# Routing rows placed tile by tile with 16-column products, a folded router product and a new order of the returned rows

**Profiler page.** The page is one execution under the profiler, slowest core; times in us unless marked ns, Lnnn a source line. Parts: engine busy times, 40 slices in busy tenths (PEclk is TensorE's granted clock), DMA queues, the critical chain, the costliest instruction groups (busy, mean ns, idle before and its releaser), DMA issues. The chain is left out here.

```text
span 1601.0 us, 36034 instructions
## 1 busy us (share of the span) xinstructions
PE 1279.8 (80%) x9368; PEld 1119.3 (70%) x9369; DVE 995.3 (62%) x2956; ACT 862.9 (54%) x2779; POOL 938.5 (59%) x973
## 2 busy tenths in 40 slices
PE   5724999999999945798888766913999999999934
PEld 4712999999999934455555445911999999999934
DVE  4699444444444446699999997699444444444456
ACT  4645555555555555544444323836555556555554
POOL 4301677777776622698888655501677777776622
PEclk8855999999999977799999997955999999999977
DMA  6510111111111152000000000200111111111165
GB/s 180 181 50 10 43 45 45 43 45 45 43 45 45 39 156 68 1 1 0 0 0 0 1 1 14 93 0 6 42 45 45 45 46 45 45 46 45 40 187 140
DMA packets 83287, 78.88 MB, mean 49 GB/s; under 512 B 11425, under 2 KB 72481, under 8 KB 82849
## 3 DMA queue, kind: packets, MB, share of 16 engines
q1 hardware_dynamic: 65824, 42.04, 9.0%
q0 software_dynamic: 17408, 36.24, 7.7%
HBM read 47.28 MB, written 30.97 MB: 49 GB/s over the span
## 5 line engine op out<-in xcount | busy, mean ns | idle before, releaser
L1021 DVE TENSOR_TENSOR act_t<-silu,psum 128x512 f32<-128x512 f32 x272 | 186.6, 686 | 289.7 <-ACT silu L601 289.0
L742 POOL DMA_INDIRECT out_dram<-slot_out,scatter_now x272 | 269.5, 991 | 165.9 <-DVE slot_out L1026 77.8
L735 POOL DMA_INDIRECT slot_h<-h_dram,gather_now x272 | 273.8, 1007 | 87.7 <-issue 66.6
L408 PE MATMUL psum<-slot_ht,ln 128*128 128x128 f32 x2176 | 298.9, 281 | 17.3 <-DVE ln L1002 13.0
L408 PEld LDWEIGHTS psum<-slot_ht,ln 128*128 128x128 f32 x2176 | 265.6, 192 | 33.6 <-DVE ln L1002 32.9
L411 PE MATMUL psum<-slot_ht,ln_t 128*128 128x128 f32 x2176 | 289.1, 276 | 0.0
L419 PE MATMUL psum<-w_down,act_t 128*128 x2176 | 287.6, 275 | 1.3 <-DVE act_t L1021 1.3
L411 PEld LDWEIGHTS psum<-slot_ht,ln_t 128*128 128x128 f32 x2176 | 266.5, 193 | 0.0
L419 PEld LDWEIGHTS psum<-w_down,act_t 128*128 128x128 f32 x2176 | 264.8, 192 | 1.6 <-issue 1.6
L601 ACT ACTIVATE silu<-psum 128x512 f32<-128x512 f32 x272 | 161.7, 594 | 177.4 <-PE psum L411 177.4
L1002 DVE COPY ln<-w_gate 128x512 f32 x272 | 115.1, 424 | 132.1 <-PE psum L411 126.1
(11 more groups left out here) (182 smaller groups left out, 2121.4 us busy)
## 6 DMA issues: line engine op xcount, KB each, us to landing
wide<-out_dram SPq DMA_DIRECT2D x64, 264.0 KB, 3.2
h_dram<-h SPq DMA_DIRECT2D x32, 256.0 KB, 2.3
slot_h<-h_dram,gather_now POOLq DMA_INDIRECT x272, 2.5
out_dram<-slot_out,scatter_now POOLq DMA_INDIRECT x272, 2.3
out_x<-x SPq DMA_DIRECT2D x16, 256.0 KB, 2.8
w_gate<-in_wg SPq DMA_DIRECT2D x1, 2048.0 KB, 8.0
w_up<-in_wu SPq DMA_DIRECT2D x1, 2048.0 KB, 12.5
w_down<-in_wd SPq DMA_DIRECT2D x1, 2048.0 KB, 16.9
```

The source lines that it names most:

```text
L408: pe.matmul(psum[:, 1 + u % 2, c * P:(c + 1) * P], gate_now[:, u % 2, c * P:(c + 1) * P], slot_ht[:, u % 2, :], start=True, stop=True)
L735: pool.indirect_dma_start(out=slot_h[:, u % 4, :], out_offset=None, in_=h_dram[:, :], in_offset=bass.IndirectOffsetOnAxis(ap=gather_now[:, ...
L742: pool.indirect_dma_start(out=out_dram[:, :], out_offset=bass.IndirectOffsetOnAxis(ap=scatter_now[:, u:u + 1], axis=0), in_=slot_out[:, u ...
L1021: dve.tensor_tensor(act_t[:, u % 2, :], silu[:, u % 2, :], psum[:, 3 + u % 2, :], ALU.mult).then_inc(act_done, 1)
```

**Timings so far.**

| | us |
|---|---|
| median of 3 runs | 1607.69 |
| lowest, highest | 1592.56, 1608.76 |
| the profiled execution | 1602.89 |
| span of its profile | 1601.0 |
| busy: TensorE, VectorE, ScalarE, GpSimd | 1279.8, 995.3, 862.9, 938.5 |

**Computes.**

```python
def _layernorm(x, axis=-1, eps=1e-05):
    ...
def _L0_ffn_ref(s, W_in, in_norm_w, Wr, expert_bias, Wg, Wu, Wd, enorm_w, out_norm_w, W_out):
    def rmsnorm(x, w):
        return x * jax.lax.rsqrt(jnp.mean(x * x, axis=-1, keepdims=True) + EPS) * w
    x = s.reshape(B * T, -1)
    h = rmsnorm(x @ W_in.T, in_norm_w)
    logits = h @ Wr.T
    _, idx = jax.lax.top_k(logits + expert_bias, TOP_K)        # 2 of 8 experts
    sel = jnp.take_along_axis(logits, idx, axis=-1)
    g_topk = jax.nn.softmax(sel, axis=-1)
    gates = jnp.zeros_like(logits).at[jnp.arange(N)[:, None], idx].set(g_topk)
    out = jnp.zeros_like(h)
    for e in range(Wg.shape[0]):
        gate = jax.nn.silu(h @ Wg[e].T)
        up = h @ Wu[e].T
        oe = rmsnorm(gate * up @ Wd[e].T, enorm_w[e])
        out = out + gates[:, e:e + 1] * oe
    s_hat = rmsnorm(out, out_norm_w) @ W_out.T
...
x = x + 0.5 * _L0_ffn_ref(_layernorm(x, axis=-1), ...)
x = x + _L0_attn_ref(_layernorm(x, axis=-1), ...)
x = x + 0.5 * _L0_ffn_ref(_layernorm(x, axis=-1), ...)
```

**Patch.** The input stage no longer subtracts the mean and divides by the deviation: the mean's removal is folded into W_in once (w_all), the router's weights are multiplied into eight more columns of the same matrix, and the deviation enters only as an epsilon under the root; the second transposition and the router's own products are gone. The two experts are found by a maximum with a priority mark, twice, in place of all pairwise comparisons. Slots of an expert are filled tile by tile. One one-hot operation now serves eight pairs, each pair's product has 16 columns (8 experts, and the current or the next slot tile of each), and eight more products with selection matrices bring these parts into the 136 slot tiles. Rows of out_dram are ordered by tile and then by choice. In the return stage the steps of VectorE and ScalarE are listed in another order, with the reciprocal as a step of its own. Removed functions that stand in the kernel above are left out here.

```diff
...
-PAIR_QUADS = TOP * TILES // 4
-PART_PAIRS = 16
-PARTS = TOP * TILES // PART_PAIRS
+PARTS = 8
+PART_TILES = TILES // PARTS
+SIDES = 2
...
-                        rows = out_dram[bass.ds((i * QUAD + w * TILES) * P, QUAD * P), :]
-                        sp.dma_start(back[:, u, w, :, :], rows.rearrange("(k p) m -> p k m", p=P)
+                        rows = out_dram[bass.ds(i * (QUAD * TOP * P), QUAD * TOP * P), :].rearrange("(k w p) m -> p w k m", w=TOP, p=P)
+                        sp.dma_start(back[:, u, w, :, :], rows[:, w, :, :]
...
+                def turn_x(i, u):
+                    if layer == 0 and i in X_PIECES:
+                        pe.wait_ge(x_loaded[X_PIECES.index(i)], 16)
+                    wait(pe, x_t_ready, off + i - 1)
                     for k in range(QUAD):
-                        last = pe.transpose(psum[:, u, k * P:(k + 1) * P], ln[:, u, k, :], ident[:, :])
-                    last.then_inc(ln_turned, 1)
+                        last = pe.transpose(psum[:, u, k * P:(k + 1) * P], x[:, i * QUAD + k, :], ident[:, :])
+                    last.then_inc(x_turned, 1)
                 def product_in(i, u):
-                    pe.wait_ge(ln_t_ready, off + i + 1)
+                    if layer == 0 and i == 0:
+                        pe.wait_ge(folded, 6)
+                    pe.wait_ge(x_t_ready, off + i + 1)
                     wait(pe, h_scaled, off + i - 1)
                     for k in range(QUAD):
-                        last = pe.matmul(psum[:, 2 + u, k * P:(k + 1) * P], ln_t[:, u, k * P:(k + 1) * P], w_in[:, :],
+                        a = (k % 2) * WIDE_IN
+                        last = pe.matmul(psum[:, 2 + 2 * u + k // 2, a:a + WIDE_IN], ln_t[:, u, k * P:(k + 1) * P], w_all[:, :],
                                          start=True, stop=True)
                     last.then_inc(h_product, 1)
-                def turn_h(i, u):
-                    pe.wait_ge(h_scaled, off + i + 1)
-                    wait(pe, h_t_ready, off + i - 1)
+                if layer == 0:
+                    pe.matmul(psum[:, 6, 0:P], ones[:, :], w_in[:, :], start=True, stop=True).then_inc(folded, 1)
+                    pe.wait_ge(folded, 2)
+                    pe.transpose(psum[:, 7, 0:P], w_all[:, 0:P], ident[:, :]).then_inc(folded, 1)
+                    pe.wait_ge(folded, 4)
+                    pe.matmul(psum[:, 6, 0:EXPERTS], w_turned[:, :], wr[:, :], start=True, stop=True).then_inc(folded, 1)
+                for t in range(GROUPS + 1):
+                    if t < GROUPS:
+                        turn_x(t, t % 2)
+                    if t >= 1:
+                        product_in(t - 1, (t - 1) % 2)
+                end_stage(pe, stage)
...
+                pe.wait_ge(picked_ready, layer + 1)
+                picks = picked_half[:, :, :].rearrange("p t e -> p (t e)")
+                pe.matmul(psum[:, 1, :], ones_half[:, :], picks, start=True, stop=True)
+                pe.matmul(psum[:, 0, :], before_half[:, :], picks, start=True, stop=True).then_inc(picks_counted, 1)
+                def place(j):
+                    pe.wait_ge(hot_ready, layer * GROUPS + j + 1)
                     for k in range(QUAD):
...
+                        t = j * QUAD + k
+                        a = (t % 32) * SIDES * EXPERTS
+                        for w in range(TOP):
+                            last = pe.matmul(psum[:, 2 + t // 32, a:a + SIDES * EXPERTS], hot_place[:, j % 2, w, k, :],
+                                             marked_rows[:, w, t, :, :].rearrange("p b e -> p (b e)"), start=w == 0, stop=w == TOP - 1)
+                    last.then_inc(hot_used, 1)
+                pe.wait_ge(rows_marked, layer + 1)
+                turns(GROUPS, [(0, place)])
+                pe.wait_ge(based_doubled, layer + 1)
+                for g in range(PARTS):
+                    last = pe.matmul(psum[:, 6, g:g + 1], based_twice[:, g * PART_TILES:(g + 1) * PART_TILES, :, :].rearrange("p t b e -> p (t b e)"),
+                                     ident[:, 0:1], start=True, stop=True)
+                last.then_inc(base_turned, 1)
+                for b in range(2):
+                    pe.wait_ge(parts_scaled, 2 * layer + b + 1)
                     for k in range(QUAD):
...
+                        last = pe.transpose(psum[:, 4 + b, k * P:(k + 1) * P], parts_now[:, (b * QUAD + k) * P:(b * QUAD + k + 1) * P], ident[:, :])
+                    last.then_inc(parts_turned, 1)
+                pe.wait_ge(selects_made, layer + 1)
+                for g in range(PARTS):
+                    if g % QUAD == 0:
+                        pe.wait_ge(parts_kept, 2 * layer + g // QUAD + 1)
+                    last = pe.matmul(psum[:, 7, 0:SLOT_TILES], parts_t[:, g * P:(g + 1) * P], selects[:, g, :],
+                                     start=g == 0, stop=g == PARTS - 1)
+                last.then_inc(rows_placed, 1)
...
+                def keep_x_t(i, u):
+                    act_e.wait_ge(x_turned, off + i + 1)
                     wait(act_e, h_product, off + i - 1)
-                    act_e.activation(ln_t[:, u, :], psum[:, u, :], ACT.Copy).then_inc(ln_t_ready, 1)
+                    act_e.activation(ln_t[:, u, :], psum[:, u, :], ACT.Copy).then_inc(x_t_ready, 1)
                 def square_h(i, u):
                     act_e.wait_ge(h_product, off + i + 1)
-                    wait(act_e, h_scaled, off + i - 1)
+                    wait(act_e, with_eps, off + i - 1)
                     for k in range(QUAD):
-                        last = act_e.activation(squares[:, u, k, :], psum[:, 2 + u, k * P:(k + 1) * P], ACT.Square,
+                        a = (k % 2) * WIDE_IN
+                        last = act_e.activation(squares[:, u, k, :], psum[:, 2 + 2 * u + k // 2, a:a + P], ACT.Square,
                                                 accum_out=sumsq[:, u, k:k + 1])
                     last.then_inc(sumsq_done, 1)
...
+                def root(i, u):
+                    act_e.wait_ge(with_eps, off + i + 1)
+                    wait(act_e, rrms_done, off + i - 1)
+                    act_e.activation(rms[:, u, :], mean_sq[:, u, :], ACT.Sqrt).then_inc(rms_ready, 1)
                 load_table(ACT.Sqrt)
-                staggered(act_e, GROUPS, 2, [(3, keep_ln_t), (6, keep_h_t), (4, square_h), (0, root_variance)])
+                staggered(act_e, GROUPS, 2, [(0, keep_x_t), (2, root), (1, square_h)])
...
+                base = base_int[:, 0, :, :].bitcast(F32)
+                act_e.wait_ge(tiles_based, layer + 1)
+                act_e.activation(based_twice[:, :, 0, :], base, ACT.Copy)
+                act_e.activation(based_twice[:, :, 1, :], base, ACT.Identity, bias=one_tile[:, 0:1]).then_inc(based_doubled, 1)
+                for b in range(2):
+                    act_e.wait_ge(parts_turned, 2 * layer + b + 1)
+                    act_e.activation(parts_t[:, b * 4 * P:(b + 1) * 4 * P], psum[:, 4 + b, :], ACT.Copy).then_inc(parts_kept, 1)
...
-                staggered(act_e, GROUPS, BACK, [(3, keep_mix_t), (2, square_mix), (0, root_back)])
+                staggered(act_e, GROUPS, BACK, [(0, root_back), (3, keep_mix_t), (2, square_mix)])
...
+                def fold():
+                    dve.wait_ge(folded, 1)
+                    dve.scalar_tensor_tensor(out=w_all[:, 0:P], in0=psum[:, 6, 0:P], scalar=-1.0 / P, in1=w_in[:, :],
+                                             op0=ALU.mult, op1=ALU.add).then_inc(folded, 1)
+                    dve.wait_ge(folded, 3)
+                    dve.tensor_scalar(w_turned[:, :], psum[:, 7, 0:P], in_norm[:, 0:1], None, ALU.mult).then_inc(folded, 1)
+                    dve.wait_ge(folded, 5)
+                    dve.tensor_copy(w_all[:, P:WIDE_IN], psum[:, 6, 0:EXPERTS]).then_inc(folded, 1)
+                def statistics(i):
+                    u = i % 2
+                    if layer == 0 and i in X_PIECES:
                         dve.wait_ge(x_loaded[X_PIECES.index(i)], 16)
-                    wait(dve, normed, off + i - 1)
                     for k in range(QUAD):
-                        last = dve.bn_stats(stats[:, u, k, :], x[:, bass.ds(i * QUAD + k, 1), :].rearrange("p a m -> p (a m)"))
+                        last = dve.bn_stats(stats[:, u, k, :], x[:, i * QUAD + k, :])
                     last.then_inc(bn_done, 1)
-                    wait_apart(dve, bn_done, off + i + 1, passed)
+                    dve.wait_ge(bn_done, off + i + 1)
                     for k in range(QUAD):
                         last = dve.bn_aggr(mean_var[:, u, k, :], stats[:, u, k, :])
                     last.then_inc(stats_done, 1)
...
+                    dve.wait_ge(stats_done, off + i + 1)
+                    dve.tensor_scalar(eps_here[:, i % 4, :], mean_var[:, u, :, 1], RMS_EPS, RMS_EPS * LN_EPS, ALU.mult, ALU.add).then_inc(added_eps, 1)
+                def add_eps(i):
+                    u = i % 2
+                    dve.wait_ge(sumsq_done, off + i + 1)
```

(129 more changed lines are left out.)

165 lines of the change are left out of this document (47 added, 118 removed).

**Estimate beforehand.** The prediction took VectorE alone to bound the routing stage, where the change acts most. Only routing's 42 us entered the sum, 1607.7 - 42 = 1566 us, range 1547 to 1584.

**After the run.** Run time went down by 4.1%.

The changed kernel takes 1538.22 us (median of 4 runs, 1534.34 to 1540.92), the kernel before 1605.97 us in the same comparison. The ratio is 0.9592, 95% interval 0.9534 to 0.965: faster by about 68 us, where 42 were forecast. The forecast range, 1547 to 1584 us, does not hold the time.

A forecast was written before the change was run, and what follows sets the result against it.

The forecast's parts named there:

- routing: Routing stage of both expert layers: VectorE alone sets the end; 78 us falls to about 56, 21 less per layer, 42 in both.
- choosing, one-hots and end: Parts of routing on VectorE: choosing and numbering about 25 us, 3 less; one-hots about 19, 19 less; end about 11, no gain.
- at 2.9 us a turn now, 2.8 then, no gain: Input stage: VectorE's short loop takes about 2.8 us per group against 2.9 now, so 0 saved, within 6 us per layer.
- this shorter drain: End of the input stage: a shorter drain is the most that is saved, 0, within 6 us per layer.
- again near 4.1 us a turn: Return stage: VectorE's 1.15 us wait for GpSimd goes, but the reciprocal waits for ScalarE's squares; turn near 4.1 us, no gain.
- The slot stage and attention stay: Slot and attention stages: unchanged by the change, so no term in the sum.
- the two stages priced at nothing: Input and return stages: input saving 0, within 6 us per layer; return no gain, its turn again near 4.1 us.

**Why the prediction was wrong: it sized routing nearly right and missed the drain and the turn.**

**Main cause, right in kind and a little small.** The prediction said that VectorE alone bounds the routing stage and that the change shortens it from 78 to about 56 us, 21 us per layer, 42 in all. It fell from 77.8 and 75.8 us to 53.3 and 52.6, 47.6 us in all. With everything else of the change kept and the routing of before put back, the routing stages took 77.8 and 75.8 us again, and the kernel 1588.7 us in place of 1538.2: about 50 of the 68 us saved are the routing. Inside it the prediction had 25, 19 and 11 us for choosing, one-hots and end; in the first layer they are 23.4, 18.2 and 11.8, against 28.7, 39.8 and 9.2 before. The one-hots are therefore the main cause, 21.6 us of the 24.4 in that layer. Choosing gave 5.3 and the end cost 2.6; no run changed these two alone.

**What makes the one-hots cheap is what is no longer built.** A one-hot matrix has a single 1 in each row, here at the pair's place within its slot tile (place matrix, 128 columns) or at its slot tile (row matrix, 136 columns). Before, VectorE made 96 row matrices besides 112 place matrices, and ScalarE made the rest beside it; this took 39.8 us. With one wide operation per eight pairs split into eight small ones VectorE still needed only 20.9 us for all 128 place matrices, against 18.2. Dropping the row matrices, whose work went into 16-column operands made by a few wide operations, gives 39.8 - 20.9 = 18.9 us in the first layer, the wide form another 2.7.

**A step that failed: the input stage "at 2.9 us a turn now, 2.8 then, no gain".** It gained 3.6 and 7.5 us, 11.1 in all. The 2.9 is a window of 46 us within the second layer's stage, divided by 16; the stage ran 54.9 us. From first to last statistics, 15 turns, VectorE took 38.6 us before and 40.9 after, so the turn was 2.6 us and is 2.7: it grew. The gain is the drain behind the last statistics, 16.3 us before and 6.5 after, since the last result comes two turns behind its statistics and no longer eight. In the first layer the drain fell from 15.2 to 6.8 us, but the statistics begin 3.1 us later, behind the folding of the weights, and the turns took 1.7 us more. The prediction named this shorter drain, put it at 0 in its sum and at 6 us per layer at most. With the old input stage put back, the input stages took 4.9 and 7.8 us more, with drains of 16.8 and 16.4 us.

**A step that failed: the return stage "again near 4.1 us a turn".** The structure was right: VectorE's wait of 1.15 us for GpSimd vanished and one for ScalarE's root, 1.07 us, took its place. The size was off: ScalarE's part, from its first step behind the mix to the end of the root, is 2.3 us, 556.9 to 559.2, where 2.6 had been put, and the rest beside the mix of 1.14 us is 0.2 us, where the sum had left 0.4; the turn is 3.66 us, against 4.08 before. From first to last scaling, 15 turns took 5.5 us less (58.1 to 52.6), part of it because the scaling now stands ahead of the mix; the tail took 2.6 to 2.9 us more. So each layer gained 2.5 to 2.9 us, 5.4 in all. With the old order of steps and the new order of rows the two return stages took 4.7 and 2.5 us more and the 1.15 us waits were back.

**"The slot stage and attention stay": their work did, their times moved without the change.** The slot stages differ by -6.6 and +1.2 us, attention by +7.7, which nearly cancel, 2.3 us in sum; that they do is luck. The slot stages do not follow the new order of rows: with slots filled in the old order they took 411.3 and 413.7 us, and a stage of 419.0 us turned up in a kernel with the new order. Nor is the -6.6 us a gain: in that first slot stage of the kernel before, 417.65 us, the turn of four slot tiles is 12.0 us, and TensorE's products wait some 0.4 us per turn for VectorE's copy of the gate weights, as in the stage of 419.0 us; in the second one, with the same code, the turn is 11.8 us and this wait all but absent. Attention follows from when VectorE's division meets GpSimd, as told below. What sets off the longer slot stage was not settled.

The sum of the parts is 47.6 + 11.1 + 5.4 + 5.4 - 7.7 = 61.8 us between the two profiled executions, against 42 forecast: 5.6 us from routing, 16.5 from the two stages priced at nothing, and -2.3 from the slot and attention stages. The 6 us left to the medians is the scatter of the executions. What put the time outside the range are three terms of the sum. The two stages priced at nothing alone would bring 1566 us down to 1549.5, just inside it; with the 5.6 us by which routing was taken too small it is 1543.9 us, below it. The rest, down to 1538.2 us, is scatter and the stages that the change does not touch.

**What to carry to other kernels.**

Before pricing a stage, find its true first and last instruction, and price its turns and its drain apart: a pipeline of 16 turns with results eight turns late spent 16 of 55 us on draining. When a matrix is built only to route values, count what VectorE writes, not how many operations write it: leaving out the 136-wide half saved 19 us, merging eight operations into one about 3. And when a reordered loop swaps one wait for another, add up the new chain from durations of that stage; 0.4 us per turn (4.08 against 3.66) decided here between nothing and 5.4 us over two layers. Last, a stage whose code is untouched can differ by 8 us between two executions: read it in several of them before its difference is put down to a change.

**What the hardware showed beyond that.**

**VectorE blocked by GpSimd, and a loop with two speeds.** In attention VectorE divides (att, both operands in on-chip memory) while GpSimd multiplies (kv). The two met as follows in the changed kernel's timeline of all engines:

```profile
700.30 0.28 DVE L1159 TENSOR_TENSOR att<-intra,recip_den 128x128 f32<-128x128 f32 x1
...
700.34 2.26 POOL L774 TENSOR_TENSOR kv<-phi,v_one 128x1152 f32<-128x1152 f32 x1 [0.46 <-DVE phi L1116]
```

```profile
881.12 0.28 DVE L1166 TENSOR_TENSOR x<-psum,x 128x128 f32<-128x128 f32 x1
881.28 2.17 POOL L774 TENSOR_TENSOR kv<-phi,v_one 128x1152 f32<-128x1152 f32 x1 [0.36 <-DVE phi L1116]
881.32 2.28 DVE L1159 TENSOR_TENSOR att<-intra,recip_den 128x128 f32<-128x128 f32 x1
```

Begun 0.04 us ahead of GpSimd the division takes 0.28 us; begun 0.04 us behind it, 2.28 us, until GpSimd is done. The turn from 881.32 to 887.87 us is 6.5 us, where most turns with the short division take 4.65. In all six profiled executions with this code the long divisions start at the 45th tile, and 10 to 13 of the 64 last 2.27 us or more. The Trainium skill, page SBUF — State Buffer, section SBUF: two separate sides, says that a VectorE operation with two inputs in SBUF and a GpSimd operation that reads SBUF take a shared pair of ports as an exclusive lock, that whichever starts first holds it for its whole instruction, and that the other is blocked. By that rule, this trace agrees for the division in both cases above. GpSimd's own operation, which by the rule would wait until the earlier division ends, 0.24 us, lasts 2.26 us there and 2.17 in the other case, 0.09 us more; here the trace agrees in kind and not in size. Over six profiled executions with the same attention code the stage's time goes with the division's total busy time: 345.6 us at 41.5, 349.4 at 44.4 and at 44.5, 351.2 at 45.9, 353.2 at 46.8, 353.3 at 46.9. With the division moved ahead of phi the stage took 328.0 us and no division over 1.26 us. The kernel's four runs then lay within 1.7 us, while seven of the kernel before in the same comparison spread over 6.3 us, and 13 in another over 26 us (1584.19 to 1610.26). Whether the two speeds make up this spread is not shown, as only profiled executions show the stage's time.

**Half-precision operands with and without a repeated element.** Two VectorE operations over 128x1024 of f16, a comparison and a product, in the first routing stage after (count | busy us, mean ns | idle before):

```profile
L971 DVE TENSOR_TENSOR hot_place<-iota_half,slots_half 128x1024 f16<-128x1024 f16 x16 | 18.2, 1220 | 0.0
...
L932 DVE TENSOR_TENSOR rows_of_picks<-pick,row_values 128x1024 f16<-128x1024 f16 x1 | 0.7, 684 | 0.0
```

The comparison repeats one element of slots_half along the innermost 128, the product steps through both operands one element at a time. The Trainium skill, page VectorE: DVE Perf Modes, section Mode 2×_1P — pack two bf16 into one 32-bit read, gives two results per cycle for 16-bit types with a step of one. The trace agrees, 684 ns with such steps in both operands against 1220 ns with the repeated element, though the two operations differ as well and no run changed this operand alone.
